# A new order of all engines behind attention, the shared sum stored by GpSimd, and two moves inside the attention step

### Which function is being tuned?

```python
def attention_branch(x, context):           # x is layer-normed already
    xn = layer_norm(x, ln_g, ln_b); cn = layer_norm(context, cln_g, cln_b)
    q = heads(xn @ Wq) * DIM_HEAD ** -0.5
    k, v = split(cn @ Wkv)
    out = softmax(q @ k.T) @ v @ Wo
    h, gate = split(xn @ Wff1)
    return out + silu(gate) * h @ Wff2

def expert_branch(x):
    shared = silu(x @ sh_up_w + sh_up_b) @ sh_down_w + sh_down_b
    scores = softmax(x @ gate_w.T)
    topk_w, topk_i = top_k(scores, 2); topk_w /= topk_w.sum() + 1e-20
    h = silu(einsum('nd,edh->neh', x, up_w) + up_b)
    ye = einsum('neh,ehd->ned', h, down_w) + down_b
    return einsum('ned,ne->nd', ye, comb) + shared

x = x + tanh(g_xattn) * attention_branch(layernorm(x), ctx)
x = x + tanh(g_ffn) * expert_branch(layernorm(x))
```

### What was edited?

In attention, TensorE makes the transposes of the next group's x behind the other work of step 7, and VectorE takes the query copy of pair 2 in step 1 instead of step 0, with the small steps of the layer norm spread anew. Behind attention the order of all engines is new: TensorE starts the shared expert's down products before the logits of the last tokens; VectorE makes the low parts of the hidden rows earlier and the tile tables after them; the low parts of the experts' weights are shared out anew between VectorE (3, 4, 8) and GpSimd (0, 1, 2, 5, 6, 7); TensorE waits for each of the first four tiles' experts alone and not for all eight. The tables are 40 long, not 44, and take fewer operations. GpSimd issues three of the four stores of the shared sum, which SyncE issued before between the gathers of tile 3 and tile 4. The arithmetic and the transfers are otherwise the same.

```diff
-NTAB = 44
+NTAB = 40
...
-            def store_tiles(j):
-
-                sp.wait_ge(dn_freed, USE_DOWN[j] + 2)
-                sp.dma_start(out[2 + TPS * j:2 + TPS * j + TPS].rearrange("b p d -> p b d"), xs[:, TPS * j:TPS * j + TPS, :]
-                             ).then_inc(written, 16)
...
-            store_tiles(0)
+            sp.wait_ge(dn_freed, USE_DOWN[0] + 2)
+            sp.dma_start(tiles_of(out, 0), xs[:, 0:TPS, :]).then_inc(written, 16)
             sp.wait_ge(tables_done, 1)
             sp.wait_ge(routed, 64 * (NG + 1))
             for t in range(4):
                 load_tile(t, t)
-            for j in range(1, TPS):
-                store_tiles(j)
             for t in range(4, 7):
                 sp.wait_ge(gT_filled, t - 3)
                 load_tile(t, t % 4)
...
                 for j in range(WINDOW):
                     sp.wait_ge(gT_filled, i * WINDOW + j)
                     load_tile(i * WINDOW + (3 + j), (3 + j) % 4)
-            sp.wait_ge(written, 16 * TPS)
+            sp.wait_ge(written, 16)
...
-                    if s == 6 and last:
-                        expert_lo(0)
-                    if s == 7 and last:
-                        expert_lo(1)
+                    if s in (5, 6) and last:
+                        expert_lo(s - 5)
...
             expert_lo(2)
-            expert_lo(3)
...
-            pool.wait_ge(written, 16 * TPS)
+            def store_tiles(j):
+
+                pool.wait_ge(dn_freed, USE_DOWN[j] + 2)
+                pool.dma_start(tiles_of(out, j), xs[:, TPS * j:TPS * j + TPS, :]).then_inc(stored, 16)
+
+            pool.wait_ge(ring_ready, 5)
+            expert_lo(5)
+            store_tiles(1)
+            expert_lo(6)
+            store_tiles(2)
+            expert_lo(7)
+            store_tiles(3)
+            pool.wait_ge(written, 16)
+            pool.wait_ge(stored, 16 * (TPS - 1))
...
-                    if s in (5, 6) and last:
-                        expert_hi(s - 5)
+                    if s in (4, 5) and last:
+                        expert_hi(s - 4)
...
             expert_hi(2)
             hidden_hi(0)
+            hidden_hi(1)
             expert_hi(3)
             act.wait_ge(dn_filled, USE_X1T + 1)
             act.wait_ge(bias_stored, 16 * 6)
             x1_hi(NG - 1, dn_ps[USE_X1T % 4])
+            hidden_hi(2)
             expert_hi(4)
-            hidden_hi(1)
+            second_exp(NG - 1)
+            hidden_hi(3)
             expert_hi(5)
-            second_exp(NG - 1)
-            hidden_hi(2)
             act.wait_ge(ff2_done, NG * NU)
             expert_hi(6)
-            hidden_hi(3)
             expert_hi(7)
             act.wait_ge(wo_done, NG * NU)
             expert_hi(8)
...
                     if s == 1:
-                        small_steps(4)
-                    elif s in (2, 3):
-                        small_steps(1)
+                        queries_lo(2, g, first, last, g)
+                    if s in (1, 2, 3):
...
                     if s in (2, 3):
-                        small_steps(5 - s)
+                        small_steps(s)
...
-                    if s == 0:
-                        queries_lo(2, g, first, last, g)
...
-                    if s == 0:
-                        small_steps(1)
+                    if s == 3:
+                        small_steps(2)
...
-            def hidden_lo(step):
-
-                for m in range(KT):
+            def hidden_lo(step, ms=(0, 1)):
+
...
+                dve.tensor_scalar(past, ntiles, -16.0, 16.0 * (REGION // P) + 1.0, ALU.mult, ALU.add)
                 link(dve.tensor_tensor(upto_n, upto, ntiles.unsqueeze(1).broadcast_to((1, NE, NE)), ALU.mult))
                 link(dve.tensor_reduce(ends, upto_n, AX.X, ALU.add))
-                ends_t = ends.unsqueeze(1).broadcast_to((1, NTAB, NE))
-                link(dve.tensor_tensor(tile_cmp, iota_tile.unsqueeze(2).broadcast_to((1, NTAB, NE)), ends_t, ALU.is_ge))
+                link(dve.tensor_tensor(tile_cmp, iota_tile.unsqueeze(2).broadcast_to((1, NTAB, NE)),
+                                       ends.unsqueeze(1).broadcast_to((1, NTAB, NE)), ALU.is_ge))
                 link(dve.tensor_reduce(tile_e, tile_cmp, AX.X, ALU.add))
-                link(dve.tensor_tensor(tile_cmp, tile_cmp, ends_t, ALU.mult))
-                link(dve.scalar_tensor_tensor(tile_unit, tile_e, float(REGION // P), iota_tile, ALU.mult, ALU.add))
-                link(dve.tensor_reduce(tile_start, tile_cmp, AX.X, ALU.max))
-                dve.tensor_scalar(tile_m, tile_e, NE - 1.0, None, ALU.min)
-                link(dve.tensor_tensor(tile_unit, tile_unit, tile_start, ALU.subtract))
-                dve.scalar_tensor_tensor(tile_row[:, 0:40], tile_unit[:, 0:40], 16.0, tile_m[:, 0:40], ALU.mult, ALU.add
-                                         ).then_inc(tables_done, 1)
+                link(dve.tensor_tensor(tile_cmp, tile_cmp, past.unsqueeze(1).broadcast_to((1, NTAB, NE)), ALU.mult))
+                link(dve.tensor_reduce(tile_sum, tile_cmp, AX.X, ALU.add))
+                dve.scalar_tensor_tensor(tile_row, iota_tile, 16.0, tile_sum, ALU.mult, ALU.add).then_inc(tables_done, 1)
+
+            def window_table():
+
+                link(dve.tensor_scalar(tile_m, tile_e, NE - 1.0, None, ALU.min))
+                by_window = tile_m.rearrange("p (w k) -> p w k", k=WINDOW)
+                link(dve.tensor_copy(pack, by_window[:, 0:NWIN, 0]))
+                for k in range(1, WINDOW):
+                    link(dve.scalar_tensor_tensor(pack, by_window[:, 0:NWIN, k], float(1 << (SHIFT * k)), pack,
+                                                  ALU.mult, ALU.add))
+                for k in range(WINDOW, WINDOW + 2):
+                    link(dve.scalar_tensor_tensor(pack[:, 0:NWIN - 1], by_window[:, 1:NWIN, k - WINDOW],
+                                                  float(1 << (SHIFT * k)), pack[:, 0:NWIN - 1], ALU.mult, ALU.add))
+                dve.tensor_copy(window, pack).then_inc(tables_done, 1)
...
             g = NG - 1
+            hidden_lo(0, (0,))
             residual(g)
             dve.wait_ge(x1_done, NG)
             for k in range(LN_STEPS):
+                if k == 3:
+                    hidden_lo(0, (1,))
                 norm_step(NG + 1, k, 4, 6, None, None, g, (x1norm_done, g))
             norm_apply(NG + 1, x_tiles(g), xrow_last[:, :, 0:D], 4, x1norm_done)
-            hidden_lo(0)
+            hidden_lo(1)
             dve.wait_ge(dn_filled, USE_X1T + 1)
             x1_lo(g, dn_ps[USE_X1T % 4]).then_inc(dn_freed, 1)
-            expert_lo(4)
+            expert_lo(3)
             gl = dn_ps[USE_GL % 4]
-            dve.wait_ge(dn_filled, USE_GL + 1)
+            dve.wait_ge(gl_filled, 1)
             dve.tensor_copy(lgT_last, gl[0:NE, 0:GT]).then_inc(lgt_done, 1)
-            hidden_lo(1)
+            hidden_lo(2)
             link(take_logits(g, gl))
             best_logits(g)
             best_experts(g)
...
             dve.wait_ge(routed, 64 * NG)
             slot_numbers(g)
             add_shared(0)
-            expert_lo(5)
-            hidden_lo(2)
+            hidden_lo(3)
+            expert_lo(4)
+            add_shared(1)
             dve.wait_ge(pad_done, 3)
             dve.wait_ge(pads_stored, 16 * (NE + 1 + NPAD))
             tables()
-            add_shared(1)
+            window_table()
             turn_table()
-            expert_lo(6)
-            hidden_lo(3)
-            expert_lo(7)
-            add_shared(2)
-            expert_lo(8)
-            add_shared(3)
 
             def tile_step(t, c, loop):
                 if runs(t + 2):
                     dve.wait_ge(xgh_done, t + 3)
                     dve.tensor_tensor(xg[1][:, c % 2], halves(bank[c % 2], 4)[:, 0:2, :], xg[0][:, c % 2].bitcast(F32),
                                       ALU.subtract).then_inc(xg_ready, 1)
+                if isinstance(t, int) and t < 0:
+                    add_shared(t + 4)
+                if isinstance(t, int) and t == -1:
+                    expert_lo(8)
...
-                    if s == NU - 1 and not last:
-                        norm_T("TXx", g, first, last, g + 1)
...
                         project(u - 2, s - 2, False)
+                    if s == NU - 1 and not last:
+                        norm_T("TXx", g, first, last, g + 1)
...
             transposes(down_bank(USE_X1T), xrow_last).then_inc(dn_filled, 1)
+            pe.wait_ge(shared_brow_in, 32)
+            shared_down(0, (0,))
             gl = down_bank(USE_GL)
             pe.wait_ge(dn_freed, USE_X1T + 1)
-            logits(gl, NG - 1).then_inc(dn_filled, 1)
-            pe.wait_ge(shared_brow_in, 32)
-            shared_down(0, (0,))
+            logits(gl, NG - 1).then_inc(gl_filled, 1)
+            shared_down(0, (1,))
             pe.wait_ge(lgt_done, NG)
             turn_logits(gl, lgT_last)
-            shared_down(0, (1,))
+            shared_down(1, (0,))
```

(32 more changed lines are left out.)

### What does the profiler show before the change?

How to read it: one execution, slowest core, us unless ns; L and a number is a source line. 1 busy time by engine, 2 the same in 40 slices (tenths; PEclk the granted TensorE clock), 3 DMA queues, 4 the chain that set the end, 5 groups by cost and what they waited for, 6 DMA issues and landing times.

```text
span 580.9 us, 14052 instructions
## 1 busy us (share of the span) xinstructions
PE 505.3 (87%) x4056; PEld 489.7 (84%) x4057; DVE 397.4 (68%) x1169; ACT 309.2 (53%) x1035; POOL 268.4 (46%) x276
## 2 busy tenths in 40 slices
PE   1779899989989998998999899899997689999920
PEld 1669899989989998998999899899977589999920
DVE  7678877677777767867767787776777955555510
ACT  2457656656655665565566466556757333444400
POOL 3347625344443533453253354436464215556663
PEclk9989999999999999999999999999997799999985
DMA  5452400000000000010000000003953366767643
GB/s 191 135 164 68 128 2 30 29 2 18 20 18 0 29 28 0 19 35 2 9 19 28 0 19 19 0 10 115 350 164 123 106 164 102 115 111 113 94 56 36
DMA packets 42579, 38.81 MB, mean 67 GB/s; under 512 B 9907, under 2 KB 41076, under 8 KB 42548
## 3 DMA queue, kind: packets, MB, share of 16 engines
q1 hardware_dynamic: 34684, 28.16, 16.1%
q0 software_dynamic: 7536, 10.27, 10.1%
q10 hardware_dynamic: 330, 0.02, 0.0%
HBM read 19.51 MB, written 18.93 MB: 66 GB/s over the span
## 4 chain that ended last, share of the span: by engine, by line
PE 61%; DVE 19%; issue 8%; ACT 6%; DMA 3%; DVEq 1%; POOL 0%; SPq 0%; POOLq 0%; ACTq 0%
PE bank L1438 11%; PE bank L1439 10%; PE bank L1440 10%; PE bank L1519 5%; PE bank L1531 4%; PE bank L1618 4%; PE bank L1608 3%; DVE norm_probs L941 3%; PE bank L1522 3%; PE bank L1669 2%; ACT norm_probs L756 2%; PE bank L1453 2%; DMA out_x<-norm_probs,th 2%; PE bank L1535 2%; DVE nmax L1078 2%
## 5 line engine op out<-in xcount | busy, mean ns | idle before, releaser
L590 POOL TENSOR_TENSOR norm_probs<-norm_probs,rden 128x512 f32<-128x512 f32 x64 | 66.6, 1040 | 128.3 <-DVE rden L1120 128.1
L1438 PE MATMUL bank<-acts,weights 128*128 128x256 f32 x384 | 110.5, 288 | 3.8 <-DVE weights L996 3.5
L1439 PE MATMUL bank<-acts,weights 128*128 128x256 f32 x384 | 108.8, 283 | 0.0
L1440 PE MATMUL bank<-acts,weights 128*128 128x256 f32 x384 | 108.5, 283 | 0.0
L756 ACT ACTIVATE norm_probs<-bank,nmax 128x128 f32<-128x128 f32 x256 | 90.6, 369 | 31.4 <-DVE nmax L1078 31.4
L683 POOL DMA_INDIRECT out_x<-norm_probs,th x39 | 60.6, 1555 | 55.7 <-DVE norm_probs L1429 30.1
L595 POOL TENSOR_TENSOR acts<-uf,acts 128x256 fp32r<-128x256 f32 x64 | 47.4, 740 | 80.0 <-ACT acts L748 80.0
L1438 PEld LDWEIGHTS bank<-acts,weights 128*128 128x128 f32 x384 | 73.2, 191 | 4.8 <-issue 3.6
L1439 PEld LDWEIGHTS bank<-acts,weights 128*128 128x128 f32 x384 | 73.3, 191 | 0.0
L1440 PEld LDWEIGHTS bank<-acts,weights 128*128 128x128 f32 x384 | 73.3, 191 | 0.0
L1125 DVE TENSOR_TENSOR acts<-bank,acts 128x512 fp32r<-128x512 f32 x64 | 44.1, 688 | 28.6 <-ACT acts L738 28.6
(11 more groups left out here) (237 smaller groups left out, 1561.4 us busy)
## 6 DMA issues: line engine op xcount, KB each, us to landing
slot_rows<-tf SPq DMA_DIRECT2D x8, 680.0 KB, 6.2
spare<-slot_rows SPq DMA_DIRECT2D x39, 128.0 KB
ct<-in_ctx SPq DMA_DIRECT2D x8, 256.0 KB, 2.8
xs<-in_x SPq DMA_DIRECT2D x8, 256.0 KB, 4.8
spare<-in_L_xattn_Wff SPq DMA_DIRECT2D x8, 256.0 KB, 4.4
out_x<-xs SPq DMA_DIRECT2D x4, 512.0 KB, 3.2
stage<-in_L_ffn_up_w SPq DMA_DIRECT2D x5, 256.0 KB, 3.2
stage<-in_L_ffn_down_w SPq DMA_DIRECT2D x5, 256.0 KB, 3.3
```

Source lines behind the costliest of these rows:

```text
L590: pool.tensor_tensor(pr[:, s % 2], pr[:, s % 2], rden[:, s % 2, :].unsqueeze(2).broadcast_to((P, 4, P)), ALU.mult).then_inc(probs_ready, 1)
L1438: pe.matmul(ps, wts[1], mov[0], start=first, stop=False, skip_group_check=True)
L1439: pe.matmul(ps, wts[0], mov[0], start=False, stop=False, skip_group_check=True)
L1440: return pe.matmul(ps, wts[0], mov[1], start=False, stop=last, skip_group_check=True)
```

### How long did it take before?

| what | value |
|---|---|
| time, median of 3 runs | 583.72 us |
| the profiled execution's own time | 582.89 us |
| its span, first to last instruction | 580.9 us |
| TensorE busy | 505.3 us (87%) |
| VectorE, ScalarE, GpSimd busy | 397.4, 309.2, 268.4 us |
| mean granted TensorE clock | 0.968 |

### What was expected?

TensorE was taken to set the pace in attention, and the gathers' wait for VectorE's tables to limit the gain behind it. Minus 7, minus 5.6 and minus 2 gave near 569 us, range 562 to 579.

### Faster or slower?

New time over old: 0.9848, so faster.

The changed kernel took 575.38 us (median of 4 runs, 574.2 to 575.96) against 583.84 us for the kernel before: 8.5 us less, a ratio of 0.9848 with a 95% interval of 0.9827 to 0.9869. The prediction was 569 us, 562 to 579.

The account below looks back on a forecast made before the run.

Parts of the forecast that it names:

- minus 7 in attention: Attention: TensorE's x transposes, moved to the end of step 7, keep about 1.0 us in each of seven groups.
- minus 7.6 behind it: Behind attention: 5.6 us from the first tile's rows landing earlier, about 2 us from the sixth tile's gather no longer late.
- The x transposes find their rows ready at the end of step 7, about 1.0 us a group kept.: Attention: about 2 us of other products run first, removing TensorE's wait of about 1.7 us a group; minus 7 us.
- the wait of the last projection for VectorE: Attention, end of step 7: the last product ahead of the moved transposes needs VectorE too, limiting the gain; about 1.0 us kept.
- the prediction's strongest case for a loss: VectorE's order fixes turned x, attention gains nothing; hidden copies, splits and stores delay 3 us: 587 us; slower 0.06.
- The query copy and the small norm steps fill gaps: about 0.: Attention, VectorE: the moved query copy and small norm steps go into VectorE's gaps, changing the time by about 0.
- The work put ahead of the tables is about what left, so they still end near 457 us.: Behind attention, VectorE: work added before the tables about equals work removed, so the gathers' tables still end near 457 us.
- The first tile's transposes start 5.6 us earlier than attention alone would bring them.: Loop start: with TensorE's 1.48 and 5.56 us waits covered, rows land near 461.5 instead of 467.15; gain 5.6 us.
- the loop keeps its pace: Loop over the tiles behind attention: its speed stays the same, so no term in the sum.
- The stores off SyncE's queue: about 2 us.: Behind attention: with the stores off SyncE's queue, the sixth tile's gather no longer comes late; about 2 us less.

### Why was the prediction right, and where it was not?

The kernel got 8.5 us faster because of the two moves in attention: with them alone, and the old order behind attention, it took 569.81 instead of 583.28 us, 13.5 us less. The new order behind attention took part of that back: alone it made the kernel 6.0 us slower (589.27 us). The prediction had the direction and a range that held the time, 562 to 579 us, but its sum of minus 7 in attention and minus 7.6 behind it was wrong in both parts. That the time still fell into the range is in part luck: the two errors partly cancelled.

*The x transposes find their rows ready at the end of step 7, about 1.0 us a group kept.* Right in mechanism, a little small. Moved alone they gave 9.4 us, 1.3 us in each of 7 groups. TensorE's wait for the normed rows fell from 12.4 to 0.8 us, and 2.6 us came back as the wait of the last projection for VectorE, which the prediction named. The turned x did not come too late for the next queries: no such wait is in the trace. So VectorE's own order did not fix the turned x to a time, as the prediction's strongest case for a loss had it.

*The query copy and the small norm steps fill gaps: about 0.* Wrong. Together they gave 4.1 us (from 573.89 us with the transposes moved alone to 569.81 us with both moves). TensorE had a second regular wait in the trace before, 5.4 us in seven groups for ScalarE's copy of the turned probabilities (L738), and with both moves it was gone. The program's order suggests how: behind that copy stands a chain that starts on VectorE, where the row maximum of step 1 came only after the query copy and the small steps at the end of step 0, and the exponentials and the probabilities follow it. That the chain is the reason, and which of the two moved pieces it was, no run separates. A list of TensorE's waits over all of attention shows the wait; the prediction took only its first line for the whole.

*The work put ahead of the tables is about what left, so they still end near 457 us.* This step failed, and it is the one reason for the loss behind attention that an experiment shows. It counted operations and not what they wait for, or what runs beside them. From the slot numbers of the last tokens to the table, VectorE took 7.8 us before and 17.0 us after (both from the start of the slot numbers' copy, 448.63 to 456.46 and 437.30 to 454.30 us), although the tables had become shorter. First it waited, 3.44 us at the longest, for hidden rows that ScalarE makes from TensorE's last up products. Then its first two table operations took 4.49 us instead of 0.31 us beside GpSimd's weight splits. With the tables ahead of the hidden rows again the kernel took 570.29 us: 5.1 us less, or 4.5 us when both are taken against the runs of the kernel before beside them. In the two profiles only about half of this lies behind attention (158.9 and 156.3 us from the start of the last attention product to the end) and the other half ahead of it, where the program is the same; so what the late tables cost is known only as 2.6 to 5.1 us. What the hold-up by GpSimd alone costs is not shown. With GpSimd's splits held back until the tile table was done the kernel took 571.51 us, about 3.9 us less, but the splits then held up the operations of the next table instead (5.64 us instead of 0.54), and the first addition came no earlier after attention (56.0 us in both).

The Trainium skill, on the page "SBUF — State Buffer", section "Who interferes with whom", says that some VectorE operations, `tensor_scalar` among them, can run in a mode that uses a port pair shared with GpSimd, and that whichever of the two issues first gets it for the whole instruction while the other "fully blocks". The trace agrees that VectorE stands still: an operation on 8 numbers took 3.28 us and ended with GpSimd's split. That it ran in such a mode, no run here shows, and it stood for longer than one instruction of GpSimd.

*The first tile's transposes start 5.6 us earlier than attention alone would bring them.* They started 8.9 us earlier (467.15 to 458.24 us), but attention alone had moved everything by 11.3 us, so the new order lost 2.4 us. The wait of 5.56 us for the last hidden rows, which it took from TensorE, was no gain, because the loop could not start before the gathers; the wait only moved to the loop's first transposes, and grew to 8.39 us. There it cost more. In the old order the slow clock after the wait fell on the shared expert's last products, and the loop began at full speed; now the loop's first tiles ran at half speed, and the time from the first transposes to the first result grew from 6.7 to 11.2 us (458.24 to 469.39 us). TensorE was busy for 8.69 us of it at a mean clock of 0.65, against 5.73 us at 1.00 for about as many products. So of the 6.9 us by which the first result came later after attention, 2.4 are the later start and 4.5 the slower first tiles; the prediction's "the loop keeps its pace" did not hold for its start.

*The stores off SyncE's queue: about 2 us.* Not tested by itself; it would be hidden in the loss of 6.0 us. In the profile before TensorE stood only 1.1 us for that gather (at 477.70 us), and after the change no such wait stands there.

What stays open: why the new order gains nothing even with the tables early. Then the kernel took 570.29 us, against 569.81 us with the old order behind the same attention, where the prediction had counted a gain of 7.6. Two things stand in its profile. The gathers went out only 7 us after the table, because SyncE first waited for a weight buffer that VectorE's split of expert 4 had to free. And the first result still took 12.4 us from the first transposes, with TensorE busy for 9.62 us at a mean clock of 0.59, and with VectorE's last two additions of the shared sum and expert 8's split in the loop's first steps; 3.9 of the 5.8 us more than before are TensorE's longer busy time, an estimate from these two profiles. No run separates them, and GpSimd's own order of splits and stores was not tested cleanly either: with its third split ahead of its second store the kernel took 575.32 us, no less, but the tables then came later too.

### What carries over to other kernels?

Put the operations that another engine's transfers wait for (here the table that starts the gathers) ahead of work that only feeds a wait you want to remove; a wait taken from TensorE was worth nothing here while the next stage couldn't start, and it came back at a place where the slow clock after it cost more. Then look at the next thing that those transfers wait for: with the table early, SyncE's own order held them. When work is moved between VectorE and GpSimd, look at what will run beside it: tiny VectorE operations lasted 1.2 to 5.7 us here beside GpSimd's splits, and a wait that frees one of them can hand the hold-up to the next. And read the whole list of the main engine's waits: a copy of 0.7 us and some small steps, moved by one step of a pipelined loop, gave 4.1 us. Where two profiles are compared, measure from a common event: two kernels with the same program up to the end of attention got there 2.6 us apart.

### What did the runs show of the hardware that was not expected?

How long a VectorE operation is held up by GpSimd depended on what GpSimd was at when it came. Each split is two GpSimd operations on 128x512 of some 1.27 us. An operation that came during one of these ended with it: a `tensor_scalar` on 1x8 took 1.20 us, and two on 1x10 took 1.12 and 1.18 us, the second of them let in between the two operations of one split. One that came while GpSimd issued the store of the shared sum was held through the issue and all splits that followed it: 3.28 us on 1x8 and 3.27 us on 1x10 with one split (two operations), 5.71 us on 1x8 with two (four operations), against 0.16 us with GpSimd waiting, and each time it ended with the last of them. Beside GpSimd's issues of indirect DMAs, in the kernel before, the same operation took 0.16 us. Meanwhile other VectorE work beside the same splits kept its time: the additions of the shared sum, which read PSUM, took 1.60 us for two both with and without a split beside them.
